# Counting edges per source block in the first gather pass of a graph network kernel, and placing bins every third tile of three products

### What does this kernel compute?

```python
edge_index = jnp.stack([src, dst])
x = _layernorm(x + segment_sum(einsum('rof,nf->rno', W, x)[etype, src], dst))        # L0
x = _layernorm(x + L1(x))    # x + (sum over edges of x[src] + x[dst]) / degree
x = _layernorm(x + L2(x))    # two rounds of relu(GCN), norm = dinv[src] * dinv[dst]
x = _layernorm(x + L3(x))    # edge MLP of two SiLU layers on [x[src], x[dst], attr, weight],
                             # summed per SOURCE node, then a node MLP
```

### What does the change do?

1. `edge_lists` keeps the source block of every edge in a bf16 tile of its own (`src_tile`, in the memory of two buffers that are used only in the edge MLP). Product 1 no longer makes it.
2. In gather pass 0, after `dve_counts` and ahead of the wait for gathered rows, VectorE counts two bins in each of the 26 later chunks (52 bins, of which 49 are used). `count_bin` is now the comparison and one reduction of 56 groups of 28 columns into half-precision counts; no scan.
3. `degrees` sums these counts over the chunks of each part (8 reductions), TensorE sums them over partitions, and VectorE copies both results out of PSUM.
4. `dve_bin_bases` no longer stands at the head of product 2 but in product 1, after the own part and before the tiles; it runs without TensorE, with the sums over parts taken in steps.
5. The bins are placed in all three products, 17, 16 and 16, after every third tile, the seventeenth after the last tile of product 1. The tile loops take 12 tiles as straight code, then three turns of twelve, then tile 48.

```diff
-        TS = [sb(f"TS{b}", [P, 512], bf16) for b in range(2)]
-        OT = [sb(f"OT{b}", [P, 512], bf16) for b in range(2)]
+        bits = sb("bits", [P, 4 * 512], bf16)
+        TS, OT = ([bits[:, (2 * a + b) * 512:(2 * a + b + 1) * 512] for b in range(2)] for a in range(2))
+        src_tile = bits[:, 0:KT]
...
                     ch.link(nc.vector.tensor_scalar(part_i, src_i, 7, None, ALU.logical_shift_right))
+                    nc.vector.tensor_copy(src_tile, part_i)
...
                         if l == 0:
                             dve_counts(dve, i, u, c, first)
+                            if not first:
+                                for n in range(2):
+                                    count_bin(dve, i * 4 + (2 * u + n - 4))
                         dve.wait_ge(gathered[u], (i + (past + 1)) * (16 * CH))
...
+        PLACE = (17, 16, 16)
+        def match_bin(dve, b, n):
+            nc.vector.tensor_scalar(hits, src_tile, bin_f[:, ds(b, 1)], None, ALU.is_equal).then_inc(bins_made, 1)
+            dve.wait_ge(bins_made, n)
+
+        def count_bin(dve, b):
+            match_bin(dve, b, b * 2 + 1)
+            with nc.allow_low_precision(reason="whole numbers up to CE"):
+                nc.vector.tensor_reduce(in_bin[:, ds(b, 1), :].rearrange("p o n -> p (o n)"),
+                                        hits.rearrange("p (n k) -> p n k", k=CE), AX.X, ALU.add).then_inc(bins_made, 1)
+            dve.wait_ge(bins_made, b * 2 + 2)
...
+        def dve_part_counts(dve):
+            here = run_parts[0].rearrange("p (h b) -> p h b", b=NT)
+            for h in range(NPART):
+                ins = nc.vector.tensor_reduce(here[:, h, :], in_bin[:, 0:NT, (UPTO[h - 1] if h else 0):UPTO[h]], AX.X, ALU.add)
+            ins.then_inc(bin_counts, 1)
...
+        def dve_take_sums(dve):
+            dve.wait_ge(bin_sums, 1)
+            nc.vector.tensor_copy(run_parts[1], PS[4][:, 0:NB])
+            nc.vector.tensor_copy(run_parts[2], PS[5][:, 0:NB])
...
+            link(nc.vector.tensor_copy(part_end[:, 0, :], by_part[0][:, 0, :]))
+            for h in range(1, NPART):
+                link(nc.vector.tensor_tensor(bin_base[:, h, :], bin_base[:, h, :], part_end[:, h - 1, :], ALU.subtract))
+                link(nc.vector.tensor_tensor(part_end[:, h, :], part_end[:, h - 1, :], by_part[0][:, h, :], ALU.add))
...
-                with eng.Fori(1, NT // 4) as i:
-                    for s in range(4):
-                        body(i, s, i * 4 + s, False)
-                body(NT // 4, 0, NT - 1, False)
+                with eng.Fori(1, NT // 12) as i:
+                    for s in range(12):
+                        body(i, s, i * 12 + s, False)
+                body(NT // 12, 0, NT - 1, False)
...
-                        if l == 1:
-                            count_bin(t)
-                        elif s % 2 == 0 and (first or not isinstance(i, int)):
-                            place_bin(i * 2 + (s // 2 + 24 * (l - 2)))
-                        elif l == 3 and isinstance(i, int) and i:
-                            place_bin(NT - 1)
+                        if s % 3 == 2:
+                            place_bin(dve, i * 4 + (s // 3 + FIRST_BIN))
...
                         own_part(dve, l)
-                        in_fours(dve, tile)
+                        if l == 1:
+                            dve_bin_bases(dve)
+                        in_twelves(dve, tile)
+                        if l == 1:
+                            place_bin(dve, PLACE[0] - 1)
...
-                    if l == 1:
-                        bin_tiles(dve)
-                    elif l == 2:
-                        dve_bin_bases(dve)
                     unless(dve, body, alone)
...
                     nc.tensor.matmul(PS[2][:, 0:1], ones[:, :], mean[:, 0:1], start=True, stop=True).then_inc(overs, 1)
+                    pe_bin_sums(pe)
...
                     nc.vector.tensor_scalar(tot[:, :], PS[7][:, 0:NT], 0.5, None, ALU.mult).then_inc(cum_sb, 1)
+                    dve_part_counts(dve)
...
                     nc.vector.tensor_scalar(cross[:, :], cross[:, :], last_dst[:, 0:1], goes_out[:, 0:1],
                                             ALU.is_equal, ALU.mult)
+                    dve_take_sums(dve)
```

More of the change, by code:

```diff
@@ L59 @@
 POS_BITS = 18
+NBINS = 2 * (NCH - 2)
 EPS = 1e-5
@@ L63 @@
 assert NCH % 2 == 0 and NCE % 2 == 0 and NH % 2 == 1
-assert UPTO[-1] == NCE and all(g * GR * P >= n * CE * P + NT * (P - 1) - P + 1 for n, g in zip(PART_TURNS, PART_GROUPS))
+assert NBINS >= NT and UPTO[-1] == NCE and all(g * GR * P >= n * CE * P + NT * (P - 1) - P + 1 for n, g in zip(PART_TURNS, PART_GROUPS))
 assert NGROUPS * GR <= TA and P * TA <= 1 << POS_BITS and TA * W % (NCH * 512) == 0
@@ L971, in dve_bin_bases @@
-        def dve_bin_bases(dve):
-            n = NPART * NT
-            here, tiles_i, tiles, ends = (run[:, a * n:(a + 1) * n] for a in range(4))
-            tiles_i = tiles_i.bitcast(i32)
-            by_part = [v.rearrange("p (h b) -> p h b", b=NT) for v in (here, tiles, ends)]
+            dve.wait_ge(bins_made, done + 4)
+        def dve_part_counts(dve):
[3 more added lines that the diff above has]
+            ins.then_inc(bin_counts, 1)
@@ new lines, in pe_bin_sums, with link @@
+        def pe_bin_sums(pe):
+            pe.wait_ge(bin_counts, 1)
+            nc.tensor.matmul(PS[4][:, 0:NB], upto[:, :], run_parts[0], start=True, stop=True)
+            nc.tensor.matmul(PS[5][:, 0:NB], ones[:, :], run_parts[0], start=True, stop=True).then_inc(bin_sums, 1)
+        def dve_take_sums(dve):
+            dve.wait_ge(bin_sums, 1)
+            nc.vector.tensor_copy(run_parts[1], PS[4][:, 0:NB])
+            nc.vector.tensor_copy(run_parts[2], PS[5][:, 0:NB])
+        def dve_bin_bases(dve):
+            made = [0]
+            def link(ins):
+                made[0] += 1
+                ins.then_inc(bin_links, 1)
+                dve.wait_ge(bin_links, made[0])
+            here, upto_here, tiles, ends = run_parts
+            tiles_i = ends.bitcast(i32)
+            by_part = [v.rearrange("p (h b) -> p h b", b=NT) for v in run_parts]
+            base = bin_base.rearrange("p h b -> p (h b)")
@@ new lines, in dve_bin_bases @@
+            link(ins)
+            link(nc.vector.tensor_tensor(tiles, ends, tiles, ALU.subtract))
+            link(nc.vector.tensor_scalar(base, tiles, float(P), -1.0, ALU.mult, ALU.add))
+            link(nc.vector.tensor_tensor(base, base, upto_here, ALU.add))
+            link(nc.vector.tensor_tensor(base, base, here, ALU.subtract))
+            link(nc.vector.tensor_copy(part_end[:, 0, :], by_part[0][:, 0, :]))
+            for h in range(1, NPART):
+                link(nc.vector.tensor_tensor(bin_base[:, h, :], bin_base[:, h, :], part_end[:, h - 1, :], ALU.subtract))
+                link(nc.vector.tensor_tensor(part_end[:, h, :], part_end[:, h - 1, :], by_part[0][:, h, :], ALU.add))
@@ L1041, in tile @@
                     def tile(i, s, t, first):
-                        if not first:
+                        if not first or s >= 4:
                             wait_counts(sp, (product_ps, t + (before_t - 3)))
-                        sp.dma_start(bufs[s], counts[ds(t, 1), :, :].rearrange("o p n -> (o p) n")).then_inc(tile_in[s], 16)
-                    unless(sp, lambda: in_fours(sp, tile))
+                        sp.dma_start(bufs[s % 4], counts[ds(t, 1), :, :].rearrange("o p n -> (o p) n"))\
+                            .then_inc(tile_in[s % 4], 16)
+                    unless(sp, lambda: in_twelves(sp, tile))
                 @block.tensor
```

101 lines of the change are left out of this document (38 added, 63 removed).

### What does the profiler show before the change?

One profiled execution on the slowest core, in us unless ns is written; L12 is line 12 of the kernel. 1 busy time (PEld: TensorE's weight loads), 2 busy tenths in 40 slices (PEclk: granted clock), 3 DMA queues, 4 the chain that ended last, 5 costly groups with the idle time before them and its releaser, 6 DMA issues. The chain is left out here.

```text
span 6870.6 us, 138942 instructions
## 1 busy us (share of the span) xinstructions
PE 4136.1 (60%) x33555; PEld 3073.8 (45%) x33556; DVE 4379.2 (64%) x15105; ACT 2310.7 (34%) x4845; POOL 3294.4 (48%) x3285
## 2 busy tenths in 40 slices
PE   7634333443333328486860477777777777778997
PEld 2311111111111118486850366666666666666776
DVE  1667777776777749897962456555555555565444
ACT  2044333443344400000020344444444444444443
POOL 0577777777777730000006755555555555556000
PEclk6566666666666659797965799999999999999999
DMA  6286666666666628484813554444444444444222
GB/s 224 71 315 209 225 240 236 211 212 232 240 229 216 209 75 337 164 314 192 300 45 128 169 167 149 161 151 162 151 159 152 158 153 158 156 156 143 78 78 66
DMA packets 547671, 1235.16 MB, mean 180 GB/s; under 512 B 203028, under 2 KB 243853, under 8 KB 510078
## 3 DMA queue, kind: packets, MB, share of 16 engines
q1 hardware_dynamic: 258268, 621.42, 27.3%
q10 hardware_dynamic: 160290, 406.74, 15.8%
q0 software_dynamic: 128608, 202.58, 9.1%
HBM read 617.24 MB, written 626.78 MB: 181 GB/s over the span
## 5 line engine op out<-in xcount | busy, mean ns | idle before, releaser
L1524 POOL DMA_INDIRECT slots<-wide_buf,key_flat x1568 | 1540.1, 982 | 1148.0 <-DVEq L1562 629.2
L583 POOL DMA_INDIRECT wide_buf<-rel_table,get_rows x1568 | 1631.7, 1041 | 553.9 <-issue 532.7
L836 PE MATMUL PS<-xt 128*128 128x392 bf16 x2496 | 727.6, 413 | 1244.6 <-DVE xt L812 1217.1
L1592 DVE TENSOR_TENSOR cross<-cross,PS 128x128 f32 x2012 | 578.8, 288 | 717.6 <-issue 507.5
L1689 PE MATMUL PS<-xt 128*128 128x128 f32 x4024 | 613.7, 298 | 601.0 <-DVE cross L1592 599.7
L836 PEld LDWEIGHTS PS<-xt 128*128 128x128 bf16 x2496 | 203.5, 109 | 1675.7 <-DVE xt L812 1556.0
L1689 PEld LDWEIGHTS PS<-xt 128*128 128x128 f32 x4024 | 519.2, 202 | 666.9 <-DVE cross L1592 564.9
L812 DVE TENSOR_SCALAR xt<-lane,key_rel 128x392 bf16<-128x392 f16 x2496 | 815.5, 327 | 0.0
L1055 PE MATMUL PS<-xt,wide_buf 128*128 128x192 bf16 x7203 | 634.6, 252 | 262.5 <-DVE xt L1090 160.1
L1055 PEld LDWEIGHTS PS<-xt,wide_buf 128*128 128x128 bf16 x7203 | 621.3, 143 | 276.8 <-DVE xt L1090 161.6
L607 DVE TENSOR_TENSOR_SCAN wide_buf<-PS,wide_buf 128x56 f32<-128x56 f32 x1792 | 402.5, 306 | 443.8 <-DMA wide_buf<-rel_table,get_rows 443.8
(11 more groups left out here) (268 smaller groups left out, 5445.2 us busy)
## 6 DMA issues: line engine op xcount, KB each, us to landing
wide_buf<-counts SPq DMA_DIRECT2D x147, 1568.0 KB, 8.2
slots<-zeros ACTq DMA_DIRECT2D x28, 6656.0 KB
xt<-slots SPq DMA_DIRECT2D x503, 364.0 KB, 3.0
q_starts<-zeros ACTq DMA_DIRECT2D x28, 3584.0 KB
wide_buf<-q_starts SPq DMA_DIRECT2D x56, 1792.0 KB
counts<-node ACTq DMA_DIRECT2D x52, 1568.0 KB
sums<-wide_buf SPq DMA_DIRECT2D x28, 1792.0 KB, 10.0
rel_table<-wide_buf ACTq DMA_DIRECT2D x49, 512.0 KB, 2.6
```

What stands on the lines that cost most here:

```text
L583: nc.gpsimd.indirect_dma_start(G[u][:, k, :], None, table, rows(get_rows[:, u, k:k + 1]))\
L836: ins = nc.tensor.matmul(PS[b][:, 0:WC], place_hot[b][:, j, :], key_hot[b][:, j, :], start=j == 0, stop=j == WJ - 1)
L1524: nc.gpsimd.indirect_dma_start(slots, rows(put_at[:, u, k:k + 1]), RB[u][:, k, :], None)\
L1592: nc.vector.tensor_tensor(agg[:, ds(at[j], P)], agg[:, ds(at[j], P)], AP[:, tile_cols(j)], ALU.add)\
```

### How long did it take before?

| | |
|---|---|
| median of 3 runs | 6891.3 us (6883.4 to 6891.5) |
| profiled execution | 6873.1 us, span 6870.6 us |
| busy: PE / DVE / ACT / POOL | 4136.1 / 4379.2 / 2310.7 / 3294.4 us |
| mean granted TensorE clock | 0.801 |
| gather pass 0 | about 220 to 2430 us |
| products 1, 2, 3 | within 2545 to 3485 us |
| edge MLP | about 3800 to 6807 us |

### Did it help?

Run time went down by 2.5%.

The changed kernel takes 6711.9 us (median of 4, 6707.8 to 6716.9) against 6887.4 (median of 4, 6882.3 to 6891.5) for the kernel before in the same session: ratio 0.9748, 95% interval 0.9733 to 0.9762. Repeated later over five rounds it took 6711.1, ratio 0.9747 (0.9734 to 0.9761). The forecast was 6721, in a range of 6692 to 6768.

A forecast was written before the change was run, and what follows sets the result against it. No engine bounds the whole: GpSimd bounds the first gather pass, VectorE the products. Terms -54.1 - 64.8 - 43.8 - 16.4 - 2.0 + 4.2 + 8 = -169 us gave 6722, rounded to 6721; range 6692 to 6768.

The forecast's parts named there:

- Products 2 and 3: Matmul loops of both products: VectorE drops under TensorE's 4.05 us per tile; 207.3 us each, saving 54.1 and 64.8.
- Rival 3: In the products, loads set a slower pace over a whole product, at 360 GB/s: 46 us, total 6760; chance 0.11.
- Product 1: First product: counting goes, 17 bins and the base calculation come, stall 1 to 1.5 us; 217.6 us, saving 43.8.
- Heads: Before the products' matmuls: bases leave product 2's head, saving 16.4 us; product 1 loses two conversions, saving 2.0.
- Degrees: Serial degrees stage: eight reductions of 3.3 to 4.1 us and two PSUM copies of 0.57 each; net +4.2 us.
- Gather pass: First gather pass: 4.9 us of VectorE counts per chunk hidden in its wait; matches cost GpSimd 8 us.
- The upper end, 32: Gather pass: each of 52 matches holds a GpSimd gather back for its whole 0.62 us, 32 us in all.
- the hole: Gather pass: VectorE's wait for landed rows ahead of the scans, 17.1 us per chunk, where added work is free.
- the allowance of 8 us for spread: Whole kernel: 8 us of spread between runs, one of the bounds giving 6694 to 6745 within the forecast.
- Rival 1: Products: TensorE's twelve-tile loop is no longer kept beside the engine and pays instruction fetches; about +35 us, 6756; chance 0.11.
- Rival 2: Gather pass: a VectorE match blocks GpSimd in full; +24 us on the forecast, 6745; chance 0.09.
- Rival 4: Gather pass, ahead of the wait for rows: VectorE becomes the bound; 7050 us at 30 us per chunk; chance 0.02.

The follow-up runs named there:

- The filler: 59 never-run VectorE writes added to the kernel with bases in the collecting stage and bins placed after the first of three tiles: 6645.0 us, ratio 0.9648.
- the loop of four: Changed kernel with TensorE's and SyncE's loops over a product's tiles back in turns of four, VectorE keeping twelve: 6710.5 us, ratio 0.9748.
- five matches: Changed kernel with each bin's match done five times in gather pass 0, same result, 208 more matches: 6710.1 us in one run.

### Why the forecast came out, and what was wrong in it

The median was forecast 9 us too high, and that it came so close is in part luck. Between the two profiled executions the sum forecast 169 us and 164.6 were measured. In it two misses of about 8 us, the gather pass and the edge network, worked against each other. The forecast also took the kernel before at 18 us over its profiled execution; the changed kernel's median lies only 4 over its own. (The prediction's sum gives 6722, put down as 6721.)

- *Products 2 and 3*: 207.3 us each forecast; 207.3 and 206.9 measured. The pace of 4.05 us a tile was 4.04, now read over 48 tiles, not ten. Rival 3 is out: DMA share 0.94 and no wait for counts over a whole product.
- *Product 1*: 217.6 forecast, 216.5 measured, bases 14.5 as forecast, stall 1.29 in the 1 to 1.5. That the cover is real was shown by taking it away (+14.1).
- *Heads*: -16.4 forecast, -15.0 measured between products 1 and 2, as VectorE waited 7.57 us instead of 6.33 ahead of the splits. Between 2 and 3 unchanged code took 2.0 more, where VectorE waits for the projection's matmuls (29.9 us against 27.7): their two parts ran at a granted clock of 0.72 and 0.56 instead of 0.80 and 0.63. Such small growths weren't in the sum.
- *Degrees*: reductions 3.42 us and two copies from PSUM at 0.56; the stage grew by about 4.1, forecast 4.2.
- *Gather pass*: the term that was mis-sized. The step "from the rows' ratio ... 52 x 0.62 us of matches cost 7 ... I take 8" carried the price of a dense chain of short comparisons over to a lone match. The last index copy moved by 0.5 us, by -0.4 in the second profile, and five times the matches gave at most 0.05 us each. The upper end, 32, stood for full blocking; it never came near. That the counts lie in the hole was right, with 5.6 us a chunk instead of 4.9.
- *Edge network*: no step had it. It took 8.3 us more in the one profile, 14.8 in the other, with the same code 510 instructions further down VectorE's program. I had costed everything behind the products at nothing. The filler shows that a shift of code can be worth 66 us there in the profiled executions (2976.8 against 2910.9) and 54 in the medians, so the allowance of 8 us for spread was luck more than reasoning. That the place of the code is the cause of these 8 to 15 us was not tried, and two profiles of the changed kernel differ by 6.5 themselves.
- *Rival 1*: out, by the loop of four. *Rival 2*: out, by five matches. *Rival 4*: shown to exist, and its edge at 13 us more than the counts that are there, 18.5 us a chunk in all; forecast 17.1 for the hole.

The first three rivals were each priced from a row, and each could be told from the forecast by a run or a row. They had no entry for a stage that the diff doesn't touch.

### What carries over to other kernels?

Place work where its engine waits for a slower one: the counts cost the gather pass half a microsecond, and product 1, where they had held TensorE up, fell by 44.9 us. Look for the cheaper form first, though: a reduction in place of scan and copy took product 1's stalls away where the counts stood, for 46 us between the starts of products 1 and 2. Put optional work behind the first item of a group, not the last, so that none is left behind the last matmul: 6 us a product here for one changed condition. And compare the unchanged stages too, as moved code, even code that never runs, can change a loop elsewhere by more than the edit is worth.

### What did the hardware show beyond that?

- 59 instructions of VectorE that are never run took 54 us off the median, and in the profiled executions 66 us of 2977 off a stage of unchanged code, whose granted TensorE clock was 0.95 instead of 0.90.
- A VectorE match of 0.62 us costs a run of GpSimd's indirect gathers 0.02 to 0.05 us, while single gathers beside a memset or a scan took 2.1 and 3.1 us instead of 0.94.
- TensorE ran 2401 matmuls of 128 x 192 without a pause in 199.7 to 201.1 us from a loop over twelve tiles, and in 200.0 to 200.5 from one over four.
- In seven kernels with the same gather pass, which differ only in later stages, its last index copy starts at 2336.8 to 2343.8 us. Why isn't shown.
